# Attention scores in 64-row halves, four rooms for adapter chunks, and another order of attention work

## What was changed

Scores of a sequence are four matmuls over 64 rows, not two over 128; the halves of rows go to two neighbouring banks, 256 columns in each, so one sequence takes both banks, where two sequences had one each. Two masked copies of the keys are made for a block instead of four. Pairs of chunk results have four rooms in SBUF instead of two. ScalarE copies one piece of the feed-forward weights for each of sequences 0 to 5, and loads the tables of Exp and Silu at other places. TensorE runs chunk 4 with sequence 0, and so on to chunk 11, then 12; chunks 13 to 15 are in the feed-forward part at M = 1, 3, 5, where only chunk 15 was, at M = 1. VectorE does each `shift` ahead of the conditioning and the key copies, and the residual of block 0 ahead of the last `shift`. The diff, cut to its core:

```diff
-HYPER_AT_B, HYPER_AT_C = {0: 5, 1: 6, 2: 7, 3: 8, 4: 9, 5: 10, 6: 11, 7: 12}, {1: 15}
+HYPER_AT_B, HYPER_AT_C = {b: 4 + b for b in range(NB)}, {1: 13, 3: 14, 5: 15}
+HY_ROOMS = 4
 QUERY, KEY, VALUE = range(3)
...
-        bank_u0, bank_u1 = bank("bank_u0"), bank("bank_u1")
+        hy_rooms = [hy_out[:, 0], hy_out[:, 1], hy_more[:, 0], hy_more[:, 1]]
+        bank_pair = whole.enter_context(nc.psum_tensor("bank_pair", [P, 2, 512], F32))
+        bank_u0, bank_s = bank_pair[:, 0], bank_pair[:, 1]
+        bank_u1 = bank("bank_u1")
...
         bank_h = bank("bank_h")
         bank_g = bank("bank_g")
-        bank_s = bank("bank_s")
         a_u = [bank_u0, bank_u1, bank_o]
         c_u = [bank_u0, bank_p]
         c_y = [bank_s, bank_u1]
         d_low = [bank_h, bank_g]
-        s_ps = [bank_u0, bank_s]
+        s_ps = bank_pair[:, :, 0:256]
         d_out = [[bank_o, bank_u0], [bank_p, bank_s]]
...
         ct_ps = bank_s[:, :].rearrange("p (w c j b) -> p w j c b", w=2, c=DC, j=4)[:, :, :, :, 0:NB]
         ct0_ps = bank_p[:, 0:DC * NB].rearrange("p (c b) -> p c b", c=DC)
-        ya_ps = bank_s[:, 0:D]
+        ya_ps = [bank_s[:, 0:D], bank_s[:, 0:D], bank_t[:, 0:D], bank_t[:, 0:D]]
         turned_q = bank_p[:, :].bitcast(BF16)
...
                     for j in range(4):
                         rows = adapter[:, 2 * i * PIECE:(2 * i + 2) * PIECE].rearrange("r (k j n) -> r k j n", k=2, j=4)
-                        sp.dma_start(rows[:, :, j], hy_out[32 * j:32 * j + 2 * NB, i % 2]).then_inc(hy_st[i % 2], 16)
+                        sp.dma_start(rows[:, :, j], hy_rooms[i % HY_ROOMS][32 * j:32 * j + 2 * NB]).then_inc(hy_st[i % HY_ROOMS], 16)
...
                 store_chunks(6)
                 store_chunks(7)
-                for i in range(2):
-                    sp.wait_ge(hy_st[i], 4 * 16 * (CHUNKS // 4))
+                for i in range(HY_ROOMS):
+                    sp.wait_ge(hy_st[i], 4 * 16 * (PAIRS_OF_CHUNKS // HY_ROOMS))
                 for g in range(BLOCKS):
...
                 rsqrt_b(1)
-                pool.wait_ge(km_made, 4 * BLOCKS)
+                pool.wait_ge(km_made, 2 * BLOCKS)
                 for i in range(3):
+                    if i == 2:
+                        rsqrt_c(0)
                     for half in range(2):
                         cols = slice(half * 1024, (half + 1) * 1024)
                         pool.wait_ge(ffn_hi_made, 2 * i + half + 1)
                         pool.tensor_tensor(wc_lo[:, i, cols], wc_raw[:, i, cols], wc_hi[:, i, cols].bitcast(F32),
                                            ALU.subtract).then_inc(ffn_lo_made, 1)
-                rsqrt_c(0)
...
                 def hyper_out(k):
                     act.wait_ge(hy_done, k + 1)
-                    wait(act, hy_st[k // 2 % 2], 4 * 16 * (k // 4))
-                    act.activation(hy_out[:, k // 2 % 2, k % 2], bank_h[:, :], ACT.Copy, scale=0.1).then_inc(hy_made, 1)
+                    wait(act, hy_st[k // 2 % HY_ROOMS], 4 * 16 * (k // (2 * HY_ROOMS)))
+                    act.activation(hy_rooms[k // 2 % HY_ROOMS][:, k % 2], bank_h[:, :], ACT.Copy, scale=0.1).then_inc(hy_made, 1)
...
                 hyper_out(1)
                 gelu_of(3, 3)
+                quants(2)
                 hyper_out(2)
+                quants_out(2)
+                act.activation(warm[:, 1:2], ones_bd[:, 0:1], ACT.Exp)
...
                     squares(2 * g, sq_made)
+                keys_raw(0)
                 hyper_out(3)
-                quants(2)
-                keys_raw(0)
-                quants_out(2)
+                quants(3)
                 queries_out(0)
-                quants(3)
-                values_out(0)
                 quants_out(3)
-                hyper_out(4)
                 act.wait_ge(a_resid_done, 3)
                 squares(2, sq_made)
-                act.activation(warm[:, 1:2], ones_bd[:, 0:1], ACT.Exp)
                 for b in range(NB):
                     if b == 3:
                         keys_raw(1)
-                        ffn_high(2, 1)
-                        queries_out(1)
+                    if b == 7:
+                        squares_b(0)
                     exponent(b)
                     if b == 0:
+                        values_out(0)
                         act.wait_ge(a_resid_done, 4)
                         squares(3, sq_made)
-                        ffn_high(0, 0)
-                        ffn_high(0, 1)
                     if b >= 1:
                         turned_out(b - 1)
-                    if b == 1:
-                        ffn_high(1, 0)
-                    if b == 2:
-                        ffn_high(1, 1)
-                        ffn_high(2, 0)
                     if b == 3:
+                        queries_out(1)
                         values_out(1)
-                    if b == 7:
-                        squares_b(0)
-                    if b in HYPER_AT_B:
-                        hyper_out(HYPER_AT_B[b])
+                    hyper_out(HYPER_AT_B[b])
+                    if b < 6:
+                        ffn_high(*divmod(b, 2))
                 turned_out(7)
-                hyper_out(13)
+                act.activation(warm[:, 0:1], ones_bd[:, 0:1], ACT.Silu)
+                hyper_out(12)
                 norm_high(0)
-                hyper_out(14)
...
                 normalise("B", 0)
                 quantise(2)
+                condition("B", 0)
                 gate(3, 3)
                 largest(3, 3)
-                condition("B", 0)
                 quantise(3)
                 def keys_out(g):
                     dve.wait_ge(k_raw_made, g + 1)
-                    for j in range(4):
+                    for j in range(2):
                         dve.tensor_scalar(km[g][:, j].rearrange("p a b -> p (a b)"), k_raw[:, :],
                                           mask[:, 2 + j:3 + j], None, ALU.mult).then_inc(km_made, 1)
                 def shift(b):
-                    scores = s_ps[b % 2][:, :].rearrange("p (a l) -> p a l", l=L)
-                    row_max = s_max[:, b % 2]
+                    scores = s_ps.rearrange("p r (a l) -> p r a l", l=L)
+                    row_max = s_max[:, b % 2].rearrange("p (r a) -> p r a", r=2)
                     dve.wait_ge(score_done, b + 1)
                     dve.tensor_reduce(row_max, scores, mybir.AxisListType.X, ALU.max).then_inc(max_done, 1)
                     dve.wait_ge(max_done, b + 1)
                     wait(dve, p_turned, b - 1)
-                    dve.tensor_tensor(prob[:, b % 2].rearrange("p (a l) -> p a l", l=L), scores,
-                                      row_max.unsqueeze(2).to_broadcast([P, 8, L]), ALU.subtract).then_inc(shift_done, 1)
+                    dve.tensor_tensor(prob[:, b % 2].rearrange("p (r a l) -> p r a l", r=2, l=L), scores,
+                                      row_max.unsqueeze(3).to_broadcast([P, 2, 4, L]), ALU.subtract).then_inc(shift_done, 1)
...
                 a_residual(2)
                 for b in range(NB):
+                    if b == 7:
+                        b_residual(0)
+                        last_squares(0)
+                    shift(b)
                     if b == 2:
                         condition("B", 1)
                     if b == 3:
                         keys_out(1)
-                    shift(b)
                     if b == 0:
...
                     if b in (3, 5):
                         attend((b - 3) // 2)
-                b_residual(0)
-                last_squares(0)
                 normalise("C", 0)
+                attend(2)
                 condition("C", 0)
                 condition_low(0)
-                attend(2)
...
                     if s == 0:
                         pe.wait_ge(q_made, 2 * g + 2)
-                        pe.wait_ge(km_made, 4 * (g + 1))
+                        pe.wait_ge(km_made, 2 * (g + 1))
                     if b == 0:
                         pe.wait_ge(prod_done, QUARTERS * TILES)
-                    if b == 1:
-                        pe.wait_ge(a_resid_done, TILES)
-                    wait(pe, shift_done, b - 1)
+                        pe.wait_ge(a_resid_done, 2)
+                    wait(pe, shift_done, b)
                     for c in range(DC):
-                        ins = pe.matmul(s_ps[b % 2][:, c * 256:(c + 1) * 256], q_half[g][:, c * BS + s].rearrange("p a b -> p (a b)"),
-                                        km[g][:, :, c * BS + s], start=True, stop=True)
+                        for r in range(2):
+                            rows = slice(64 * r, 64 * (r + 1))
+                            ins = pe.matmul(s_ps[:, r, c * P:(c + 1) * P], q_half[g][rows, c * BS + s].rearrange("p a b -> p (a b)"),
+                                            km[g][rows, :, c * BS + s], start=True, stop=True)
                     ins.then_inc(score_done, 1)
...
                     if b == 2:
                         pe.wait_ge(v_made, 2 * BLOCKS)
```

(50 more changed lines are left out.)

## The program it belongs to

```python
# 0: gated feed-forward with quantised activations and ternary weights
h = x * ((cond @ norm_w.T + 1)[:, None, :] * rsqrt(mean(x * x) + 1e-6))
val, gate = split(h @ up_w.T); h = val * gelu(gate)
x = act_quant(h) @ weight_quant(down_w).T + x
# 1: attention of 16 heads of 16, then a gated feed-forward of width 1024
q, k, v = heads(n @ W_q.T), heads(n @ W_k.T), heads(n @ W_v.T)   # n: x normalised and conditioned
attn = softmax(0.25 * q @ k.T)
x = x + a_alpha * ((attn @ v) @ W_o.T)
x = x + f_alpha * (silu(m @ gate_w.T) * (m @ hidden_w.T) @ out_w.T + out_b)   # m: x normalised and conditioned
# 2: layer norm with a bias made from cond
# 3: adapter with its own weights for each sequence
Wd_b = Wd + 0.1 * (cond @ Wdd.T + bdd);  Wu_b = Wu + 0.1 * (cond @ Wdu.T + bdu)   # Wdd, Wdu: 32768 x 64 each
out = x + relu(x @ Wd_b + bd) @ Wu_b + bu
```

## Baseline

| What | Value |
|---|---|
| time, median of 3 runs | 154.99 us (154.23 to 155.07) |
| time of the profiled execution | 153.8 us |
| its span on the slowest core (core 7) | 152.2 us |
| spans of the 8 cores | 146.7 to 152.2 us |
| busy: TensorE, VectorE, ScalarE, GpSimd | 132.9, 85.5, 79.2, 53.6 us |
| HBM read, written | 28.41 MB, 2.62 MB |
| share of the chain that ended last: PE, DMA, ACT, DVE | 58%, 12%, 10%, 10% |

### Profiler output for the unedited kernel

The page is one execution under the profiler, slowest core; times in us unless marked ns, Lnnn a source line. Parts: engine busy times, 40 slices in busy tenths (PEclk is TensorE's granted clock), DMA queues, the critical chain, the costliest instruction groups (busy, mean ns, idle before and its releaser), DMA issues.

```text
span 152.2 us, 2948 instructions; the slowest of 8 cores (146.7 to 152.2 us)
## 1 busy us (share of the span) xinstructions
PE 132.9 (87%) x1130; PEld 98.8 (65%) x1130; DVE 85.5 (56%) x177; ACT 79.2 (52%) x162; POOL 53.6 (35%) x65
## 2 busy tenths in 40 slices
PE   6199999699998996399998998789999989997872
PEld 2057866557645862177865675278999889995651
DVE  0065587789595505506295945677277496742620
ACT  3066647695435867942977446465253333433342
POOL 3014767100010000200079992003343169998200
PEclk9956999999999999969999999999999999999999
DMA  4999999999999999999746999412297000000011
GB/s 94 244 290 311 178 346 362 317 327 321 351 351 340 333 325 336 336 328 297 265 71 258 281 285 351 109 20 50 31 287 259 2 0 2 4 0 0 11 62 69
DMA packets 8782, 31.22 MB, mean 205 GB/s; under 512 B 1280, under 2 KB 3840, under 8 KB 6080
## 3 DMA queue, kind: packets, MB, share of 16 engines
q1 hardware_dynamic: 8624, 30.51, 64.2%
q10 hardware_dynamic: 144, 0.52, 1.3%
HBM read 28.41 MB, written 2.62 MB: 204 GB/s over the span
## 4 chain that ended last, share of the span: by engine, by line
PE 58%; DMA 12%; ACT 10%; DVE 10%; issue 4%; SPq 2%; POOL 1%; POOLq 0%; DVEq 0%; ACTq 0%
PE bank_u L73 8%; DMA adapter_weights<-hy_out 8%; PE bank_u L75 7%; PE bank_u L74 7%; PE bank_h L1085 5%; DMA first<-first_in 5%; ACT wc_hi L515 2%; PE bank_g L1199 2%; PE bank_p L73 2%; PE bank_p L75 2%; PE bank_p L74 2%; PE bank_t L1092 2%; PE bank_u L1151 2%; PE bank_p L1161 2%; PE bank_h L1026 1%
## 5 line engine op out<-in xcount | busy, mean ns | idle before, releaser
L1085 PE MATMUL bank_h<-ring,small 128*32 128x512 f32 x128 | 16.9, 598 | 4.3 <-ACT hy_out L507 4.3
L435 POOL TENSOR_TENSOR act_lo<-act_f,act_hi 128x256 fp32r<-128x256 f32 x16 | 11.8, 737 | 21.4 <-ACT act_hi L664 21.4
L428 POOL TENSOR_TENSOR wc_lo<-wc_raw,wc_hi 128x1024 fp32r<-128x1024 f32 x6 | 14.0, 2385 | 14.3 <-DVE km L863 14.3
L381 POOL TENSOR_SCALAR mean_sq<-sumsq 128x2 f32<-128x2 f32 x6 | 1.1, 192 | 38.2 <-ACT xn L467 37.7
L507 ACT ACTIVATE hy_out<-bank_h 128x512 f32<-128x512 f32 x16 | 9.5, 593 | 5.4 <-PE bank_h L1085 3.7
L598 ACT ACTIVATE prob<-prob 128x512 f32<-128x512 f32 x8 | 5.0, 627 | 12.4 <-DVE prob L874 12.4
L664 ACT ACTIVATE act_hi<-act_f 128x256 fp32r<-128x256 f32 x16 | 6.7, 419 | 8.9 <-DVE act_f L942 8.9
L73 PE MATMUL bank_u<-h_hi,wc_hi 128*128 128x256 f32 x32 | 9.3, 291 | 1.7 <-ACT h_hi L519 1.5
L73 PE MATMUL bank_u<-wa_hi,a_hi 128*128 128x512 f32 x22 | 10.1, 461 | 0.0
L74 PE MATMUL bank_u<-wa_lo,a_hi 128*128 128x512 f32 x22 | 9.2, 418 | 0.0
L73 PE MATMUL bank_p<-h_hi,wc_hi 128*128 128x256 f32 x32 | 9.1, 286 | 0.0
(11 more groups left out here) (200 smaller groups left out, 384.5 us busy)
## 6 DMA issues: line engine op xcount, KB each, us to landing
ring<-w_hyper SPq DMA_DIRECT2D x16, 1024.0 KB, 11.4
wc_raw<-w_ffn SPq DMA_DIRECT2D x3, 1024.0 KB, 11.7
adapter_weights<-hy_out SPq DMA_DIRECT2D x32, 64.0 KB, 4.9
ring<-w_up SPq DMA_DIRECT2D x3, 512.0 KB, 10.8
ring<-w_down SPq DMA_DIRECT2D x1, 1024.0 KB, 15.9
wb<-w_attn SPq DMA_DIRECT2D x1, 1024.0 KB, 19.3
wd<-adapter_weights SPq DMA_DIRECT2D x2, 512.0 KB, 6.3
wu<-adapter_weights SPq DMA_DIRECT2D x2, 512.0 KB, 7.3
```

Of the source, the lines that this page charges most:

```text
L428: pool.tensor_tensor(wc_lo[:, i, cols], wc_raw[:, i, cols], wc_hi[:, i, cols].bitcast(F32), ALU.subtract).then_inc(ffn_lo_made, 1)
L435: pool.tensor_tensor(act_lo[:, m], act_f[:, m % 2], act_hi[:, m].bitcast(F32), ALU.subtract).then_inc(act_lo_made, 1)
L1085: ins = pe.matmul(bank_h[32 * j:32 * (j + 1), :], cond2[:, :], slot_of(HYPER_PIECE[k])[:, j * 512:(j + 1) * 512], start=True, stop=True)
```

## Forecast, written ahead of the run

TensorE's order was taken to set the end from 46 us until the feed-forward part, so only removed idle time or cheaper matmuls help. Gains of 3 + 1.5 + 2.4 - 1, about 6 us, gave 149.0 us, range 145.0 to 153.5.

## Timing with the edit

Slower: a run takes 0.66% more time than it did.

The changed kernel takes 155.11 us (median of 18 runs, 154.68 to 156.67), and the kernel before, run beside it, 154.47 us (18 runs, 152.94 to 155.28). The ratio is 1.0066, with a 95% interval of 1.0043 to 1.0088: about 1 us slower, where 5 to 6 us faster were forecast. In some executions of any kernel the cores of a die run at a lower granted clock and take longer; ratios here, and the medians of the experiments, go by the other executions alone. The profiled execution took 155.19 us and has a span of 153.4 us on its slowest core, core 1.

What follows compares the result with a forecast made beforehand.

Steps and rivals of the forecast that it cites:

- waits for a store and for ScalarE: Start of attention: four rooms, one weight copy per sequence and an earlier table load give back about 3 of 3.5 us.
- VectorE's order: Near sequences 3 and 7: earlier shifts and residual, and two key copies less per block, shorten waits by an estimated 1.5 us.
- cheaper scores: Attention on TensorE: halves of 64 rows might overlap; 0.3 us counted for each of 8 sequences, 2.4 us.
- a single score buffer: Attention: the next scores must wait for the shift of the sequence before; about 1 us taken back.
- Moving chunks 13 and 14 is neutral: Adapter chunks moved into the feed-forward part: 0.86 us each on TensorE in either place, so no change.
- The way to the other side: Attention and adapter: failed row halves, buffer waits and late reload eat the gains, ending near 156.5 us; slower had chance 0.11.
- row halves that bring nothing: Scores in attention, in the slower case: the halves of 64 rows don't overlap.
- a buffer that makes each of seven sequences wait 1 us: Scores in attention, in the slower case: each of seven sequences waits about 1 us for the single buffer.
- a late reload of the adapter: After the last chunk, some 12 us later: the reload may hold GpSimd; slack hides most, or 1 us in the slower case.

## Afterwards

### Why the prediction was wrong

The forecast was 149.0 us (145.0 to 153.5): 3 us from waits for a store and for ScalarE, 1.5 us from VectorE's order, 2.4 us from cheaper scores, less 1 us for a single score buffer; the measured ratio is 1.0066. The change did make attention faster, and two other parts of it took the gain back, each worth about 2% of the time when put back alone: a collision of VectorE with GpSimd, and two chunks that left a wait for a full stretch.

**The sum lacked a term: GpSimd's reciprocal root ahead of its last two subtractions.** The root belongs to the norm of block 0 for the feed-forward part, and the subtractions make the low parts of the feed-forward weights. The new order was shown in the diff and left out of the forecast, which priced the changes on TensorE, ScalarE and VectorE. The root has to wait for the squares of block 0, which come near the end of attention, so the two subtractions behind it run just when the root's result sets VectorE free to normalise. The two normalisations then took 4.77 us instead of 0.62, as long as the subtractions (4.71 us). This is the first main cause of the lost gain. With the old order of GpSimd put back alone the two took 0.61 us again, and the ratio went from 1.0066 to 0.9857; with the new order alone put into the kernel before, they took 4.77 us there, and that kernel went to 1.0394 (1.0321 to 1.0468).

The Trainium skill, in "SBUF — State Buffer", section "Who interferes with whom", says that VectorE and GpSimd share one pair of ports, that `tensor_scalar` can take it in its fast mode, and that the one that issues second fully blocks until the first is done. The trace agrees: GpSimd's first subtraction began at 86.33 us, VectorE's first normalisation at 86.42, and the two normalisations took as long as the two subtractions. The kernel before had already shown it on a small scale: the same two operations for block 1 took 1.16 us there, at 113.74 us on core 7, beside a GpSimd subtraction of 0.74 us.

**"Moving chunks 13 and 14 is neutral" was false.** This is the second main cause. The step priced each of these two adapter chunks at 0.86 us on TensorE in either place; it took TensorE as full everywhere. But just ahead of the feed-forward part TensorE waits for the norm (1.48 us in the kernel before, behind both chunks), and there the chunks had been nearly free; in the feed-forward part each stands in the chain with 0.99 us. And with them gone the wait was 3.62 us, and the granted clock fell after it to 0.50, the 1.2 GHz level, for about 4 us on the slowest core. With only these two chunks put back the rest of the kernel fell from 57.0 to 53.0 us, and the ratio to 0.9846. Filling the gap with useless matmuls instead gave back 1.7 us, the clock's share; that share shows without added work too, for with GpSimd's old order the rest was 1.5 us shorter on the five cores whose clock stayed up than on the three where it fell. The other 2.4 us of the difference are the chunks themselves, 2 us, and 0.4 us that no run explains.

**The collision, the chunks and the clock account for the result.** The norm starts 7.1 us earlier. Between the norm and the feed-forward part 5.4 us are lost (4.2 us of collision, 1.3 us of the attend ahead of the conditioning), and behind that 4.2 us. With the root and the chunks both put back, the kernel takes 148.39 us beside 153.13 us for the kernel before, a ratio of 0.9693 (0.9659 to 0.9727).

**The gains came, though not all where they were placed.** With the two parts put back the kernel gained 3.1%, where the forecast of 149.0 us came to 3.9%. The waits of TensorE for ScalarE's evictions at the start of attention, priced at 3 us, were 3.5 us on the slowest core and 2.1 to 4.1 us on the others (median 2.6), and are gone. Most of that was ScalarE's queue of weight copies; only on four cores did TensorE wait for an eviction that the store held up. The scores cost TensorE 0.65 us a sequence instead of 0.97, 0.32 us where 0.3 was counted; the trace doesn't separate overlap of the halves from other reasons. For the single score buffer, for which 1 us was taken back, the weight loads for scores waited 1.9 us in all for VectorE's shifts, and 1.7 us before. But from the third scores to the last the changed kernel takes 0.6 us longer (24.2 us, where it took 23.6), though five scores became cheaper: a 0.66 us turn of block 0 now lies in that stretch, and TensorE waits there twice for the turned probabilities (0.5 us each) and once for an attend (0.8 us). No run tells whether the single buffer has a part in that. The residual and squares ahead of the last shift gave more than was counted: the norm starts 1.3 us after the last shift begins, where it was 4.1 us (85.02 against 83.69, and 92.08 against 87.97).

**The way to the other side was named wrongly.** The forecast feared row halves that bring nothing, a buffer that makes each of seven sequences wait 1 us, and a late reload of the adapter. The scores did get cheaper, and their weight loads waited 0.2 us longer in all. The reload can't have held much: with the chunks late and the clock up the rest was 55.4 us, 2.4 us more than with the chunks put back, and 2 us of that are the chunks.

### What to carry to other kernels

When an instruction is moved on an engine off the critical path, look at what will run beside it on the others, above all on VectorE beside GpSimd, and not only at what it waits for. Work that stands in a wait costs little there and its full time in a full stretch, so a transfer between two stretches is neutral only if both are full; and a wait that is emptied may cost the clock of the stretch behind it. A change of many parts that comes out even can hold a large gain: here two parts of it hid 3.7% (1.0066 to 0.9693).

### What the runs showed of the hardware

A `tensor_scalar` of VectorE over 128x256 float32 in SBUF, 0.34 to 0.35 us when alone, took 2.4 us when a GpSimd subtraction of 128x1024 float32 had begun 0.1 us ahead of it; each of two such operations in a row took as long as one subtraction (2.41 and 2.44 us beside 2.35 to 2.41 us). A sum of squares on VectorE, 0.42 us alone, took 0.92 us beside a GpSimd subtraction of 0.74 us (kernel before, core 7, at 111.59 us). VectorE's shifts and reciprocals, which read PSUM, kept their lengths beside the same large subtractions (a maximum 0.68 us, a reciprocal 1.76 us, between 71 and 77 us in the changed kernel).

TensorE's idle stretch just ahead of the feed-forward part went with the clock behind it, but not by its length alone. After 3.62 us the granted clock fell to 0.50 on all eight cores; after 1.05 us and 1.36 us it fell on none. After 2.35 us it fell on three of eight cores in a kernel where TensorE had worked for 3 us ahead of that stretch, and on all eight in one where it had idled for another 1.36 us shortly before. And adding 2.76 us of matmuls without use made a kernel 0.8% faster against its own parent (1.0066 to 0.9984), since the granted clock stayed at 1.00 and did not fall to 0.50.
